# Every second numerator of a state-space scan moved from GpSimd to VectorE

## The edit

For every odd unit the numerator is made by VectorE: after product k=1 of the even unit before it, VectorE, which at that place has done scan k=0 and `weigh`, multiplies the same two SBUF tiles, and then does scan k=1. GpSimd does not make this product, and waits for VectorE's before it goes on to its own product k=2. Numerators of even units stay on GpSimd.

```diff
@@ GpSimd, scan stage
                         if k == 1 and u + 1 < UNITS:
-                            numerator(u + 1)
+                            if (u + 1) % 2 == 0:
+                                numerator(u + 1)
+                            else:
+                                pool.wait_ge(num_ready, b * UNITS + (u + 2))
@@ VectorE, scan stage
+                def numerator(u):
+
+                    dve.wait_ge(b_row[u % 2], b * (UNITS * 8) + (u // 2 * 16 + 16))
+                    if u >= 2:
+                        dve.wait_ge(num_turned, b * UNITS + (u - 1))
+                    v.tensor_tensor(NUM[:, u % 2, :], DTU[:, u // NS, :], BS[u % 2], ALU.mult).then_inc(num_ready, 1)
+
                 def keep(d):
@@
                         dve.wait_ge(drive_ready, b * (UNITS * 4) + (4 * u + k + 1))
+                        if k == 1 and u + 1 < UNITS and u % 2 == 0:
+                            numerator(u + 1)
                         a, w = banks(k // 2 * 2), RING[:, (4 * u + k) % SLOTS, :]
```

## The computation

```python
dt = softplus(dt @ W_dt + b_dt)
A = -exp(A_log)                                   # 384 channels x 16 states
log_decay = cumsum(einsum('bld,dn->bldn', dt, A), axis=1)
dB_u = einsum('bld,bln->bldn', dt, B_mat) * u[..., None]
decay = exp(log_decay)
h = decay * cumsum(dB_u / (decay + 1e-12), axis=1)
y = einsum('bldn,bln->bld', h, C_mat) + u * D_param
# y1..y4: the four directions, each put back in image order; y = y1 + y2 + y3 + y4
```

## The kernel as it stood

| what | before |
|---|---|
| median of 3 runs | 4825.01 us (4822.18 to 4828.79) |
| profiled execution, its own time | 4832.86 us |
| its span | 4831.0 us |
| busy in the span: PE, DVE, ACT, POOL | 76%, 70%, 59%, 60% |
| granted TensorE clock, mean | 0.912 |
| busy in 100 us from 300 us: PE, DVE, ACT, POOL | 82.61, 88.49, 93.75, 100.00 us |
| the same in 100 us from 700 us | 84.00, 72.64, 41.49, 62.84 us |

### Its profile

How to read it: one execution, slowest core, us unless ns; L and a number is a source line. 1 busy time by engine, 2 the same in 40 slices (tenths; PEclk the granted TensorE clock), 3 DMA queues, 4 the chain that set the end, 5 groups by cost and what they waited for, 6 DMA issues and landing times.

```text
span 4831.0 us, 31158 instructions
## 1 busy us (share of the span) xinstructions
PE 3668.1 (76%) x8528; PEld 1535.0 (32%) x8528; DVE 3379.4 (70%) x2196; ACT 2868.3 (59%) x1955; POOL 2883.0 (60%) x1404
## 2 busy tenths in 40 slices
PE   3788888878378888887847888888784788888878
PEld 1233333334123333333412333333341233333334
DVE  5888875376578887537557888753755888875375
ACT  3999963043399996314339999631433999963143
POOL 2999984130299997412029999741202999974120
PEclk7999999889699999988869999998886999999888
DMA  0222220000022222000002222200000222220000
GB/s 16 96 94 90 88 88 0 0 0 7 9 99 92 87 96 80 0 0 0 7 8 99 93 87 96 80 0 0 0 7 9 98 94 87 96 80 0 0 0 7
DMA packets 63246, 228.91 MB, mean 47 GB/s; under 512 B 8656, under 2 KB 9472, under 8 KB 61536
## 3 DMA queue, kind: packets, MB, share of 16 engines
q1 hardware_dynamic: 63072, 226.91, 14.2%
HBM read 223.21 MB, written 3.67 MB: 47 GB/s over the span
## 4 chain that ended last, share of the span: by engine, by line
POOL 35%; PE 32%; issue 14%; DVE 11%; ACT 4%; DVEq 3%; DMA 1%; POOLq 1%; SPq 0%; ACTq 0%
PE PS L967 32%; POOL ARENA L418 25%; POOL ARENA L404 9%; DVEq L307 2%; DVE ARENA L931 2%; DVE PS L693 2%; ACT ARENA L632 2%; DMA STREAM<-in_x 1%; DVE ARENA L898 1%; DVE ST L664 1%; DVE ARENA L733 0%; DVE ARENA L879 0%; DVE PS L691 0%; DVE ARENA L693 0%; DVE ARENA L707 0%
## 5 line engine op out<-in xcount | busy, mean ns | idle before, releaser
L967 PE MATMUL PS<-ARENA,IDENT 128*128 128x512 f32 x3872 | 1814.7, 610 | 691.6 <-DVE ARENA L758 406.3
L758 DVE TENSOR_TENSOR_SCAN ARENA<-PS,ARENA 128x1024 f32<-128x1024 f32 x768 | 1751.7, 2286 | 277.8 <-POOL ARENA L418 256.9
L418 POOL TENSOR_TENSOR ARENA<-ARENA 128x1024 f32<-128x1024 f32 x768 | 1806.9, 2462 | 0.3
L967 PE MATMUL PS<-ARENA 128*128 128x512 f32 (+8 forms) x3360 | 1403.8, 579 | 205.5 <-DVE ARENA L931 116.3
L967 PEld LDWEIGHTS PS<-ARENA,IDENT 128*128 128x128 f32 x3872 | 696.5, 190 | 1807.7 <-DVE ARENA L758 684.4
L967 PEld LDWEIGHTS PS<-ARENA 128*128 128x128 f32 (+5 forms) x3360 | 607.8, 186 | 993.9 <-issue 908.4
L558 ACT ACTIVATE ARENA<-ARENA,GCOL,A 128x2048 f32<-128x2048 f32 x384 | 783.3, 2088 | 2.4
L386 POOL TENSOR_TENSOR ARENA<-ARENA 96x1024 f32<-96x1024 f32 (+1 forms) x136 | 324.5, 2386 | 449.4 <-ACT ARENA L510 438.8
L549 ACT ACTIVATE ARENA<-ARENA 128x1024 f32<-128x1024 f32 x192 | 386.7, 2014 | 0.0
L632 ACT ACTIVATE ARENA<-ARENA,A 128x4608 f32<-128x4608 f32 x48 | 197.4, 4137 | 194.4 <-PE PS L967 194.2
L558 ACT ACT_TABLE_LOAD x188 | 241.2, 1283 | 112.1 <-DVEq L307 108.8
(11 more groups left out here) (124 smaller groups left out, 2612.9 us busy)
## 6 DMA issues: line engine op xcount, KB each, us to landing
ARENA<-bc_rows SPq DMA_DIRECT2D x288, 512.0 KB, 4.7
STREAM<-bc_rows SPq DMA_DIRECT2D x96, 512.0 KB, 3.6
STREAM<-in_x SPq DMA_DIRECT2D x8, 768.0 KB, 5.9
ARENA<-in_w SPq DMA_DIRECT2D x8, 576.0 KB, 8.8
ARENA<-in_ke SPq DMA_DIRECT2D x4, 1008.0 KB, 13.1
out_x<-STREAM SPq DMA_DIRECT2D x4, 768.0 KB, 4.3
ARENA<-in_wout SPq DMA_DIRECT2D x8, 288.0 KB, 10.6
ARENA<-in_win SPq DMA_DIRECT2D x4, 480.0 KB, 14.4
```

What stands on the lines that cost most here:

```text
L418: nc.gpsimd.tensor_tensor(slot, slot, by, ALU.mult).then_inc(drive_ready, 1)
L758: v.tensor_tensor_scan(w, a, w, 0.0, ALU.mult, ALU.add).then_inc(h_ready, 1)
L967: return nc.tensor.matmul(to, w, x, start=start, stop=stop)
```

## On the chip

Slower: a run takes 1.3% more time than it did.

The change makes the kernel slower: 4890.81 us (median of 4 runs, 4884.71 to 4898.71) against 4826.9 us (4822.18 to 4831.47), a ratio of 1.0133, interval 1.0115 to 1.0151. Forecast was 4857 us, slower by 32 us; the direction is right, and the loss is 64 us, twice the forecast.

The account below looks back on a forecast made before the run. The prediction took GpSimd to bound the scan stage; 14 us for the 96 places and 18 us for the lost lead, on 4825 us, gave 4857 us, range 4830 to 4882.

Parts of the forecast that it names:

- the freed product turns into a wait as long: Scan stage, GpSimd's product k=2: ends 581.6 to 581.85 us against 581.60; 0.15 us on each of 96 places, +14 us.
- The steps up to the numerator's end: VectorE in the scan: `weigh` from 576.87 to about 578.0 us, numerator 1.2 with start-up, ending near 579.2.
- the lead at the start of each stage: Start of each image's scan stage: GpSimd, bound to VectorE's numerator, loses its lead; 4.5 us per image, +18 us.
- The other side that was named: Scan: VectorE reaches the place early enough, 0.3 us gained at each of 96 places; about 4800 us, chance of faster 0.06.

## Review

### Why the prediction was right in its mechanism and wrong in its size

**The main cause.** The change takes 96 GpSimd products of 2.3 us away, 223 us, and GpSimd waits 264.9 us for VectorE in their place. The numerator stands behind scan k=0 and `weigh` (the product of the summed states with the row of C) on VectorE, and scan k=0 can't start before GpSimd's product k=0 has ended. Scan, `weigh`, numerator and handover take some 4.8 us from there, and GpSimd's own product k=1 fills only 2.3 of them, so GpSimd is idle for 2.48 us at each place where VectorE keeps up. That the order of the chain is the cause was shown by moving the numerator ahead of `weigh`, with GpSimd's wait kept: the wait fell to 1.34 us at the best places and to 1.83 in the mean, from 265 to 176 us in all, and the kernel took 4796.79 us, faster than the 4827.0 before.

**Right: the freed product turns into a wait as long.** The prediction put 0.15 us of loss on each of the 96 places where VectorE makes a numerator, 14 us. Measured were 0.20 us: from the start of `weigh` to the end of product k=2 it takes 4.93 us in place of 4.73. The steps up to the numerator's end came out as forecast, 2.33 us from the start of `weigh`; the handover to GpSimd, 0.23 us, and the product, 2.37 us, together took a few hundredths more than the 0.15 us allows for.

**Right: the lead at the start of each stage.** GpSimd was forecast to lose its lead over a late VectorE, 4.5 us per image, 18 us in all. In the trace it is 4.4 us in the first image: GpSimd waits 7.16 us at the third unit (a unit is one block of channels with one state), because VectorE had waited 2.81 us for TensorE before its `weigh`.

**Wrong: a term was missing in the scan.** The prediction's sum held the lateness of VectorE at the start only. VectorE is late twice more per image, after it has copied a finished block out of PSUM (1.20 us) and waited 1.22 us for TensorE; before the change it caught up with no loss, after it GpSimd waits 3.80 us in place of 2.48, and each costs 1.5 us: 12 us over four images. With the numerators at the start and behind those copies left on GpSimd, a scan stage was 3.5 us longer than before and not 11.3 to 12.3, and the kernel took 4836.12 us.

**Wrong: the sum was taken as the whole effect.** 14, 18 and the missing 12 make 44 us; the four scan stages grew by 46.6 us in the trace. By these alone the kernel would have taken about 4873 us, inside the forecast range of 4830 to 4882. The prediction put all other stages at nothing, with no reason given. But the medians lie 64 us apart in the first measurement and 59 in the second, and in the two traces 5 and 12 us lie in stages with the same instructions, before and after the scan. In the first trace the same matmuls were busy 12.2 us longer in the stages after the scan, in the last image 420.75 us at a granted clock of 0.88 in place of 415.28 at 0.89. That this also makes up the rest of the 64 us is not shown, and why the clock was lower is open; with the numerators at the late places left on GpSimd the stages after the scan were 17 us shorter than before, so it need not be an effect of the change.

**The other side that was named, VectorE early enough and about 4800 us,** is not reached by this place. The place ahead of `weigh` reaches it, with 4796.79 us, though not for nothing: with `weigh` later, TensorE stood still for up to 2.60 us in place of 1.45, and its granted clock from 200 to 600 us was 0.95 to 0.97 in place of 1.00.

**Where the 223 us could have gone.** The wait is not idle caution. Without it the kernel took 4874.05 us, since VectorE's product with two operands in SBUF ran only once GpSimd's current product had ended, 3.26 us in place of 1.22. With one of these operands read from PSUM instead (and other values, therefore) it took 1.21 us beside GpSimd's products, and the kernel 4706.68 us. So the gain was barred twice: by the chain with the wait, and by the two SBUF operands of VectorE's product without it. Beyond that ScalarE, busy 99.43 of 100 us, is the next bound, at 21.33 us for two units against 23.17 before.

### What to carry to other kernels

Work moved off the bounding engine pays only if its result comes earlier than that engine would have made it itself: add up the chain from the bounding engine's last output to the moved operation's end, handover included, and put the moved operation ahead of work of the helper that can come later. Then count what that work now holds up: here it was TensorE, and part of the gain went there. A fixed place also gives away the bounding engine's lead, so look for every stretch in which the helper is late now at no cost. Before letting GpSimd and VectorE run side by side, look where VectorE's operands lie: two in SBUF or one in PSUM was worth 167 us here.

### What the runs showed of the hardware that was not expected

- A VectorE product of two SBUF operands, 128x1024, beside GpSimd's products took 3.26 us in place of 1.22, beginning during one of them and ending 1.08 us after it did; with one operand in PSUM it took 1.21 us. The scans, with one operand in PSUM and one in SBUF, ran beside GpSimd's products at 2.2 to 2.3 us in every kernel.
- GpSimd, waiting for VectorE's numerator, started 0.21 to 0.23 us after it had ended, in the change (two more waits, already fulfilled, stand behind this one in its list). In the kernel without this wait, where GpSimd waited for the numerator directly ahead of the product that uses it, it was 0.08 to 0.09 us. That the two further waits make the difference was not tested. With no wait its products follow each other every 2.32 us.
- With the numerator ahead of `weigh`, TensorE stood still for 2.60 us at one place, where it was 1.45 before; then came a few microseconds at a granted clock of 0.50 (1.2 GHz), and VectorE waited 1.97 us for its sums. It is no fixed rule: from 300 to 680 us of that trace the clock fell within 6 us after 6 of 7 standstills of 2.6 us, after 3 of 8 of 2.1 to 2.2 us, and after none of 19 of 1.4 us.
- With the same code the stages after the scan took from 503.3 to 515.1 us in seven traces with four images each. What makes them differ was not found.
